# Every fourth head pair scored once, with queries on the partitions, and its probabilities turned by a transfer

**Profiler page.** The page is one execution under the profiler, slowest core; times in us unless marked ns, Lnnn a source line. Parts: engine busy times, 40 slices in busy tenths (PEclk is TensorE's granted clock), DMA queues, the critical chain, the costliest instruction groups (busy, mean ns, idle before and its releaser), DMA issues.

```text
span 990.5 us, 39211 instructions
## 1 busy us (share of the span) xinstructions
PE 968.2 (98%) x15932; PEld 767.8 (78%) x15932; DVE 854.4 (86%) x1743; ACT 733.4 (74%) x1180; POOL 861.8 (87%) x849
## 2 busy tenths in 40 slices
PE   7899999999999999999999999999999999989998
PEld 6577777787787887777778878877888887767776
DVE  6898988888888898899888988898888988768787
ACT  4687777778777777777777777777777778677775
POOL 5789898989886999999999999999899999878885
PEclk9999999999999999999999999999999999999999
DMA  6112232342323333223333332233433333367885
GB/s 136 44 31 53 47 74 53 62 64 64 79 43 51 64 84 65 61 51 59 85 63 64 58 83 39 61 61 83 65 63 64 63 64 63 79 126 158 168 171 129
DMA packets 242786, 74.08 MB, mean 75 GB/s; under 512 B 218032, under 2 KB 240304, under 8 KB 242608
## 3 DMA queue, kind: packets, MB, share of 16 engines
q1 hardware_dynamic: 240528, 71.05, 36.7%
q10 hardware_dynamic: 2080, 0.52, 0.3%
HBM read 11.41 MB, written 8.39 MB: 20 GB/s over the span
## 4 chain that ended last, share of the span: by engine, by line
PE 92%; DVE 2%; ACT 2%; issue 1%; DMA 1%; POOL 1%; SPq 0%; DVEq 0%; ACTq 0%; POOLq 0%
PE S L765 11%; PE PV L790 8%; PE M L725 7%; PE PV L792 6%; PE PV L791 6%; PE QK L712 5%; PE QK L714 5%; PE QK L713 5%; PE misc L765 5%; PE S L757 5%; PE M L843 2%; PE M L808 2%; PE M L845 2%; PE M L844 2%; PE misc L757 2%; PE M L810 2%
## 5 line engine op out<-in xcount | busy, mean ns | idle before, releaser
L1325 POOL TENSOR_TENSOR pl<-p 128x1024 f16<-128x1024 f32 x253 | 476.6, 1896 | 33.1 <-ACT p L1102 32.8
L1526 DVE TENSOR_REDUCE negmax<-M 128x4 f32<-128x1024 f32 x252 | 306.7, 1217 | 22.2 <-PE M L725 16.2
L1110 ACT ACTIVATE QKh<-QK 128x512 f16<-128x512 f32 x251 | 149.5, 596 | 142.2 <-PE QK L714 141.4
L1102 ACT ACTIVATE p<-S,s_exp 128x1024 f32<-128x1024 f32 x173 | 192.2, 1111 | 56.9 <-PE S L765 56.3
L790 PEld LDWEIGHTS PV<-V,p 128*128 128x128 bf16 x2048 | 186.6, 98 | 47.1 <-issue 36.3
L790 PE MATMUL PV<-V,p 128*128 128x65 f16 x2048 | 214.8, 193 | 4.5 <-DVE O L1540 3.6
L791 PE MATMUL PV<-V,p 128*128 128x64 f16 x2048 | 213.2, 192 | 0.0
L792 PE MATMUL PV<-V,pl 128*128 128x65 f16 x2048 | 212.5, 194 | 0.0
L1546 DVE TENSOR_TENSOR QKl<-QK,QKh 128x512 f16<-128x512 f32 x251 | 172.3, 687 | 43.3 <-ACT QKh L1110 42.2
L791 PEld LDWEIGHTS PV<-V,p 128*128 128x128 bf16 x2048 | 189.0, 97 | 4.7
L792 PEld LDWEIGHTS PV<-V,pl 128*128 128x128 f16 x2048 | 188.7, 97 | 0.0
(11 more groups left out here) (246 smaller groups left out, 2472.4 us busy)
## 6 DMA issues: line engine op xcount, KB each, us to landing
y_kept<-yTb SPq DMA_DIRECT2D x32, 128.0 KB, 1.7
yT<-y_kept SPq DMA_DIRECT2D x16, 256.0 KB, 3.4
result<-X SPq DMA_DIRECT2D x15, 256.0 KB, 3.0
X<-in_L_attn_query SPq DMA_DIRECT2D x7, 512.0 KB, 4.2
OT<-O SPq DMA_TRANSPOSE x64, 4.1
shift<-negmax SPq DMA_TRANSPOSE x63, 2.3
O<-in_L_attn_Wk ACTq DMA_DIRECT2D x2, 256.0 KB, 4.8
O<-in_L_attn_Wq SPq DMA_DIRECT2D x2, 256.0 KB, 5.6
```

The lines of the kernel that those rows point to most:

```text
L1102: e.activation(p32[r][:, :, :, :].rearrange("p i m n -> p (i m n)"), score_bank(p)[:, :], ACT.Exp, scale=s_exp[:, :]).then_inc(s_ex, 1)
L1325: e.tensor_tensor(pl[r][:, :, :, :].rearrange("p i m n -> p (i m n)"), p32[r][:, :, :, :].rearrange("p i m n -> p (i m n)"), p_high(r).rea ...
L1526: e.tensor_reduce(dst[:, :, NB * jj:NB * jj + NB], max_bank(p)[:, :].rearrange("p (i t m) -> p i t m", i=2, t=NB), AX.X, ALU.max, negate=T ...
```

**Starting point.**

- median of 3 runs: 992.97 us (990.68 to 994.6)
- the profiled execution, time: 992.29 us
- the profiled execution, span in the trace: 990.5 us
- TensorE matmuls busy: 968.2 us (98%)
- VectorE busy: 854.4 us (86%)
- GpSimd busy: 861.8 us (87%)
- ScalarE busy: 733.4 us (74%)
- TensorE's share of the chain that ended last: 92%

**Reference program.**

```
def _L0_attn_ref(query, Wq, Wk, Wv, Wp, bp):
    q = einsum('bnd,hde->bhne', query, Wq) * scale
    k = einsum('bmd,hde->bhme', query, Wk)
    v = einsum('bmd,hde->bhme', query, Wv)
    attn = softmax(einsum('bhne,bhme->bhnm', q, k), axis=-1)
    out = einsum('bhnm,bhme->bnhe', attn, v)
    out = swapaxes(out, -1, -2).reshape(B, N, E * H)
    return dot(out, Wp) + bp
...
x = x + attn(layernorm(x))
x = x + ffn(layernorm(x))      # ternary weights, 128 -> 512 -> 128, GELU, inner layer norm
```

**Modification.** The pairs with p % 4 = 3 from 87 to 235 (38 of them) become direct. A direct pair is scored in full with queries on the partitions, into the misc banks, at the head of its double step; it has no rough scores and no shift. VectorE takes the row maxima from these scores, ScalarE scales them to a bias and makes the exponentials in four instructions, one for each head and half of the queries, copies their high parts into a packed buffer, and GpSimd writes the low parts there. One transfer turns the buffer, and the weighted sums read the turned copy. The weighted sums of all pairs in the double steps come one pair later. The buffers lie in tiles of the feed-forward part that are unused then.

```diff
+def direct(p):
+    return p % 4 == 3 and DIRECT_0 <= p < DIRECT_1        # 87, 238
+def direct_no(p):
+    return sum(direct(k) for k in range(p))
+def maxima_to(p):
+    return p + 1 - direct_no(p + 1)
+def exps_to(p):
+    return p if direct(p) else p + 2 if direct(p + 1) else p + 1
...
 # TensorE
             def max_scores(p):
...
-                    e.wait_ge(s_mx, p if p >= FIRST else p - 1)
+                    e.wait_ge(s_mx, maxima_to(p - 1) if p >= FIRST else p - 1)
...
+            def direct_scores(p):
+                h, lo = QKh[p % QK_RING], QKl[p % QK_RING]
+                e.wait_ge(s_qklo, p + 1)
+                e.wait_ge(s_ex, exps_to(p - 2))
+                for t in range(NB):
+                    tok = slice(t * P, (t + 1) * P)
+                    for n, (q, k) in enumerate(((h, h), (lo, h), (h, lo))):
+                        for i in range(2):
+                            rows = head_rows(i)
+                            op = e.matmul(misc_pair[:, i * 512 + t * N:i * 512 + (t + 1) * N], q[rows, 0, tok], k[rows, 1, :],
+                                          start=n == 0, stop=n == 2, skip_group_check=True)
...
             def two_steps(t):
+                if direct(t + 1):
+                    direct_scores(t + 1)
                 if t > TWO_0:
                     e.wait_ge(*two_free(t - 2))
                 max_scores(t + MAX_LEAD)
                 scores(t)
-                scores(t + 1)
-                max_scores(t + 1 + MAX_LEAD)
-                weighted(t - 2)
+                if not direct(t + 1):
+                    scores(t + 1)
+                if not direct(t + 1 + MAX_LEAD):
+                    max_scores(t + 1 + MAX_LEAD)
+                weighted(t - 3)
                 queries_keys(t + Q_LEAD + 1)
...
-                weighted(t - 1)
+                weighted(t - 2)
                 queries_keys(t + Q_LEAD + 2)
 # ScalarE
+            def direct_exps(p):
+                r, d = p % P_RING, direct_no(p)
+                e.wait_ge(s_dmx, d + 1)
+                e.activation(bias_rows[:, :, :], neg_rows[:, :, :], ACT.Identity, scale=s_exp[:, :]).then_inc(s_dbias, 1)
+                e.wait_ge(s_dbias, d + 1)
...
+                for i in range(2):
+                    for t in range(NB):
+                        op = e.activation(p32[r][:, i, t, :], misc_pair[:, i * 512 + t * N:i * 512 + (t + 1) * N], ACT.Exp,
+                                          scale=s_exp[:, :], bias=bias_rows[:, i, t:t + 1])
+                op.then_inc(s_ex, 1)
+            def direct_high(p):
...
+                e.activation(p_rows[:, 0, :].bitcast(BF16), p_high(p % P_RING).rearrange("p i m n -> p (i m n)"),
+                             ACT.Copy).then_inc(s_dhi, 1)
...
             def two_steps(t):
...
-                exps(t)
-                exps(t + 1)
+                if direct(t + 1):
+                    direct_exps(t + 1)
+                    exps(t)
+                    direct_high(t + 1)
+                else:
+                    exps(t)
+                    exps(t + 1)
                 qk_high(t + Q_LEAD + 1)
 # GpSimd
             def two_steps(t):
+                if direct(t + 1):
+                    direct_low(t + 1)
                 p_low(t)
...
-                p_low(t + 1)
+                if not direct(t + 1):
+                    p_low(t + 1)
 # VectorE
+            def direct_max(p):
...
+                e.tensor_reduce(neg_rows[:, :, :], misc_pair[:, :].rearrange("p (i t m) -> p i t m", i=2, t=NB),
+                                AX.X, ALU.max, negate=True).then_inc(s_dmx, 1)
...
             def two_steps(t):
...
+                if direct(t + 1):
+                    direct_max(t + 1)
                 max_out(t + MAX_LEAD)
                 qk_low(t + MAX_LEAD + 1)
-                max_out(t + MAX_LEAD + 1)
-                sums_inverse(t - 2)
-                normalise(t - 2)
+                if not direct(t + 1 + MAX_LEAD):
+                    max_out(t + MAX_LEAD + 1)
+                sums_inverse(t - 3)
+                normalise(t - 3)
                 qk_low(t + Q_LEAD + 1)
...
-                sums_inverse(t - 1)
-                normalise(t - 1)
+                sums_inverse(t - 2)
+                normalise(t - 2)
 # the transfer, in the double step after the direct pair's
+            def turn_p(p):
+                d = direct_no(p)
+                e.wait_ge(s_dhi, d + 1)
+                e.wait_ge(s_dlo, d + 1)
+                if d:
+                    e.wait_ge(s_pv, p - 3)
+                e.dma_start_transpose(p_turned.rearrange("p (c n) -> p c n", n=P),
+                                      p_rows.rearrange("p s c -> p (s c)")).then_inc(p_in_turned, 16)
```

More of the change, by code:

```diff
@@ L40 @@
 ROWS_END = NT - 4
-Y_LAG, Y_LOW, Y_TURN, Y_KEEP = 2, 4, 6, 8
+Y_LAG, Y_LOW, Y_TURN, Y_KEEP = 2, 4, 8, 12
 L_LOAD, Y_RING = 2, 3
@@ L44 @@
 TWO_0, TWO_1 = 80, 240
+DIRECT_0, DIRECT_1 = 87, 238
 LOW_ON_DVE = (NP - 5, NP - 3, NP - 1)
@@ L87, in in_two @@
     return TWO_0 <= t < TWO_1
+def direct(p):
[6 more added lines that the diff above has]
+    return p if direct(p) else p + 2 if direct(p + 1) else p + 1
 def weighted_pair(t):
-    return t - PV_LAG if 0 <= t - PV_LAG < NP and t != TWO_1 else None
+    return t - PV_LAG if 0 <= t - PV_LAG < NP else None
 def max_pairs(t):
@@ L149, in low_on_pool_before @@
 def low_on_pool_before(p):
-    return p - sum(d < p for d in LOW_ON_DVE)
+    return p - sum(d < p for d in LOW_ON_DVE) - direct_no(p)
 def shift_group(t):
@@ L384, in layer @@
         yT = [sb(f"yT{i}", [P, FG, 2, P], F16) for i in range(Y_RING)]
-        a = [sb(f"a{i}", [P, F]) for i in range(A_RING)]
+        a_all = sb("a_all", [P, A_RING, F])
+        a = [a_all[:, i, :] for i in range(A_RING)]
+        p_rows = a_all[:, 2:4, :].rearrange("p a f -> p (a f)").bitcast(F16).rearrange("p (s c) -> p s c", s=2)
+        p_turned = a_all[:, 0:2, :].rearrange("p a f -> p (a f)").bitcast(F16)
+        neg_rows, bias_rows = sb("neg_rows", [P, 2, NB]), sb("bias_rows", [P, 2, NB])
         zTh = [sb(f"zTh{i}", [P, FC, P], BF16) for i in range(3)]
@@ L419, in layer @@
         s_sc, s_ex, s_pl, s_pl_dve = sem("s_scores"), sem("s_exp_done"), sem("s_p_lo"), sem("s_p_lo_dve")
+        s_dmx, s_dbias, s_dhi, s_dlo, p_in_turned = (
+            sem(f"s_direct_{n}") for n in ("max", "bias", "p_hi", "p_lo", "p_transposed"))
         s_pv, s_rs, s_o = sem("s_pv"), sem("s_rsum"), sem("s_o")
@@ L645, in sp_program @@
                         turn_shift(shift_group(t))
+                    if t and direct(t - 1):
+                        turn_p(t - 1)
                     if x_split_batch(*divmod(t - 1, HP)) is not None:
@@ L745, in scores @@
                 elif TWO_0 + 1 < p < TWO_1:
-                    e.wait_ge(s_ex, p - 1)
+                    e.wait_ge(s_ex, exps_to(p - 2))
                 elif p == PAIRED:
-                    e.wait_ge(s_mx, NP)
+                    e.wait_ge(s_mx, maxima_to(NP - 1))
                 elif p > PAIRED:
@@ L768, in scores, with p_parts @@
                                 op.then_inc(s_sc, 1)
+            def direct_scores(p):
+                h, lo = QKh[p % QK_RING], QKl[p % QK_RING]
+                e.wait_ge(s_qklo, p + 1)
+                e.wait_ge(s_ex, exps_to(p - 2))
+                for t in range(NB):
[5 more added lines that the diff above has]
+                                          start=n == 0, stop=n == 2, skip_group_check=True)
+                            if t == NB - 1 and n == 2:
+                                op.then_inc(s_sc, 1)
+            def p_parts(p, i, m, t):
+                if direct(p):
+                    parts = p_turned.rearrange("p (s i t m n) -> p s i t m n", s=2, i=2, t=NB, m=NB)
+                    return parts[:, 0, i, t, m, :].bitcast(BF16), parts[:, 1, i, t, m, :]
+                tok = slice(t * P, (t + 1) * P)
+                return p_high(p % P_RING)[:, i, m, tok], pl[p % P_RING][:, i, m, tok]
             def weighted(p):
                 b, j = divmod(p, HP)
-                r = p % P_RING
-                ph = p_high(r)
-                if p in LOW_ON_DVE:
+                if direct(p):
+                    e.wait_ge(p_in_turned, 16 * (direct_no(p) + 1))
+                elif p in LOW_ON_DVE:
                     e.wait_ge(s_pl_dve, LOW_ON_DVE.index(p) + 1)
@@ L784, in weighted @@
                 for t in range(NB):
-                    tok = slice(t * P, (t + 1) * P)
                     for i in range(2):
@@ L789, in weighted @@
                             v = V[b % 2][:, m, 2 * j + i, :]
-                            e.matmul(PV[:, c0:c0 + E + 1], ph[:, i, m, tok], v[:, E:2 * E + 1], start=m == 0, stop=False)
-                            e.matmul(PV[:, c0:c0 + E], ph[:, i, m, tok], v[:, 0:E], start=False, stop=False)
-                            op = e.matmul(PV[:, c0:c0 + E + 1], pl[r][:, i, m, tok], v[:, E:2 * E + 1],
+                            hi, lo = p_parts(p, i, m, t)
```

(61 more changed lines are left out.)

**After the run.** Run time went up by 6.4%.

The kernel took 1056.08 us (median of 3 runs, 1054.8 to 1057.31) against 992.97 us: a ratio of 1.0642, 95% interval 1.0624 to 1.0661, 63.1 us slower.

The account below looks back on a forecast made before the run. The prediction took TensorE as the bound, busy 99.78 us of 100. A net +1.1 us per four pairs (38 x 1.1 = 42 us) and ScalarE's 8 us, partly taken up by bubbles, gave 1037 us, range 1015 to 1062.

Parts of the forecast that it names:

- The direction: Whole kernel: slower by 4.4%, at a chance of 0.92; the same 0.03, faster 0.05.
- the larger wait: Direct double steps: TensorE waits 1.5 us for bank M before the maximum scores of pair t+7.
- The wait at bank M: Direct double steps: TensorE has 1.1 us of work against VectorE's two maxima, 2.43 us, and waits 1.5 us with hand-overs.
- two hand-overs: Between TensorE and VectorE around the maxima: 0.1 us each, raising the wait from about 1.3 to 1.5 us.
- TensorE's saving: Double steps: four maximum and four shift matmuls go for 38 pairs, 0.44 us per four pairs, 17 us in all.
- ScalarE's lateness: Direct step: about 2 us more ScalarE work delays the queries and keys copy, costing TensorE perhaps 0.2 us, 8 us in all.
- The transfer of the probabilities: Double steps: it has over a double step to land and should cost nothing.
- the forecast without ScalarE: Per four pairs: the 1.5 us wait less the 0.44 us saved on TensorE, net about +1.1 us, 42 us over 38.

**Why the prediction was right on the direction and short on the size.**

It forecast 1037 us, range 1015 to 1062; 1056.08 us were measured. The direction and the larger wait were right. The step that was too small is what ScalarE's added work costs TensorE, and two changes that came along with the direct pairs had no price at all.

**The wait at bank M, right in place and size.** In a double step with a direct pair, t being the first of its two pairs, TensorE's maximum scores of pair t+7 need bank M, which VectorE frees only after the direct maximum and the maximum of pair t+6. A wait of 1.5 us in each of the 38 direct double steps was forecast, and TensorE waits 1.48 us. The 0.2 us in it for two hand-overs were an estimate without a row behind it; the trace shows 0.02 us from the direct scores to VectorE and 0.14 us from VectorE back to TensorE. This is the first half of the main cause: the change puts 1.23 us of new work at the head of VectorE's queue, between TensorE and a bank that TensorE needs back at once.

**TensorE's saving, nearly there, and partly taken back.** Forecast were 0.44 us per four pairs, from the lengths of the groups on the chain; TensorE's busy time fell by 0.24 us, from 13.14 to 12.90. With ScalarE's order swapped, so that only the wait at bank M was left, it fell by 0.40: TensorE was busy 358.60 of 400 us, at 14.21 us per four pairs. So most of what was missing belongs to the wait behind ScalarE: the first matmul after it takes 0.28 us on the chain of waits where the next takes 0.11, and the trace counts this 0.17 us as busy.

**ScalarE's lateness, under-sized.** Forecast: about 2 us more work, 0.2 us of it felt by TensorE, 8 us in all, partly taken up by bubbles; no row stood behind the 0.2 us. The added work was 0.30 + 1.93 + 1.07 - 1.11 = 2.19 us, and ScalarE's busy share, forecast at about nine tenths, came to 0.80, as the step grew longer. TensorE was idle for it for 0.26 us in each direct double step, and with the 0.17 us at the restart it cost 0.43 us, 38 x 0.43 = 16 us; nothing was taken up. With the high part of the next queries and keys put ahead of the 1.07 us copy the kernel took 1041.17 us, 14.9 us less. What was missed is that this queue is the longer of two that run side by side: it, and not the wait at bank M, set when the direct double step ended, as the step became 0.43 us shorter by the swap while the wait at bank M stayed at 1.48 us.

The direct exponentials took 562 ns each for 256 columns, half of the 1111 ns that 1024 columns took before. The Trainium skill (ScalarE: Activation LUTs, "What ACT_TABLE_LOAD costs") has a fixed part of 186 ns, 93 ns more for each of scale and bias that is an operand, and 0.833 ns a column; as an estimate from that page, 585 ns, near the 562 of the trace.

**The main cause, as the runs show it.** A direct pair's first results go through two queues, VectorE's and ScalarE's, ahead of work that TensorE waits for: 1.48 us at bank M behind VectorE, and 0.26 us, 0.43 with the restart, behind ScalarE. Shortening the direct maximum, which both queues wait for (over 16 keys of each row in place of 256), gave 26.3 us, swapping ScalarE's order alone 14.9 us, and both 50.6 us of the 63.1: 1005.45 us. The two alone add up to 41.2 us, less than both together, as the other queue then holds TensorE. With both, the kernel is 5.4 us faster than the same kernel without direct pairs (1010.86 us). That this is due to the order around the direct pairs, more than to their work, is shown for ScalarE, where a swap gave 14.9 us with no work left out. For VectorE it is not shown: the short maximum leaves out 1.0 us of its 1.23 us, and no run moved the whole direct maximum behind the others.

**The lag of the weighted sums, not priced.** The prediction gave it no term. With only this lag left of the change (the weighted sums one pair later, no direct pairs) the kernel took 1005.40 us, 12.4 us more than before: the second exponential of a double step waits for weighted sums of its own double step, up to 1.2 us, and bank M comes free 0.33 us late every four pairs. In the changed kernel no such wait of TensorE is in the list; how much of the 12.4 us is still in its time stays open.

**The y transfers, not priced.** Moving the transfers of the feed-forward input from 6 and 8 steps to 8 and 12 costs 4.8 us in the changed kernel (1051.25 us with them put back). The loss is in the tail, where TensorE waits 3.2 us once and then runs some 5 us at 1.2 GHz; with the transfers put back that wait is 1.0 us and the granted clock stays at 1.00.

**The transfer of the probabilities, free as forecast.** It landed in 4.7 us (4.3 to 6.3), and none of TensorE's listed waits in the double steps is for it. No run isolates it.

**The sum.** Per four pairs the forecast was 1.5 + 0.2 - 0.44 us, taken down to 44 / 38 = 1.16; measured were 1.48 + 0.26 - 0.03 - 0.24 = 1.47, where the 0.03 is TensorE's idle time before. With ScalarE's order swapped four pairs took 14.21 - 13.17 = 1.04 us more than before, next to the 1.06 of the forecast without ScalarE; ScalarE's part is the other 0.43. The difference, 0.31 x 38 = 12 us, and the tail's 6 us are most of the 19 us that the forecast fell short by. Counted by runs instead: the lag and the late y transfers without direct pairs cost 17.9 us (1010.86 us), the direct pairs on top of them 45.2 (1056.08 - 1010.86). That 45.2 is close to the 44 us of the forecast is partly luck: the forecast set the direct pairs against the kernel without the lag, and its term for ScalarE was too small.

**What to carry to other kernels.**

Work taken off the bounding engine didn't pay here, as what replaced it stood ahead, in other engines' queues, of what the bounding engine needed next. So write down, for each queue, what the new instruction is put in front of. Follow every queue that the new work enters to where it comes back to the bounding engine; the shorter one hides behind the longer, and mending one alone gives less than its share. Count a wait dearer than its idle time: 0.26 us of it cost 0.43 here. And price the changes that come along (a lag, a ring that is one shorter, a transfer moved) as terms of their own.

**What was not expected of the hardware.**

In the tail TensorE waited 1.9 us and, some 8 us later, 3.2 us, and it was busy 2.02 of the 5 us from 940; in the 5 us behind that the granted clock was 0.50. With the second wait at 1.0 us the clock stayed at 1.00. The 28 waits of 1.48 us in the double steps, one every 14.64 us, left it at 1.00.
